# Query and key columns laid out dimension-major, and the stacks copied from the parts inside SBUF

## The chip, the cores and the metric

The kernel runs on one core of a Trainium2 chip. The metric is the device time of one execution in microseconds (us). Before the change the median of three runs is 3096.14 us (3092.87 to 3097.87).

## What is computed

The reference runs four blocks over 32 batch items of 256 rows by 256 features, each on the layer-normalised `x` and added to `x` with the tanh of a gate:

```python
x = x + tanh(g_xattn[0]) * cross_attention(norm(x), ctx, mask)             # layer 0
x = x + tanh(g_ffn[0])   * gated_recurrence(norm(x))                       # over the items, in layer 0's pass
x = x + tanh(g_xattn[1]) * cross_attention(norm(x), ctx, probs, mask)      # layer 1
x = x + tanh(g_ffn[1])   * (self_attention(norm(x)) + top2_experts(norm(x)))  # layer 2
```

Each attention has 16 heads of 16 dimensions. Queries are `x @ wq + bq`; keys and values come from a context of 120 rows in layers 0 and 1, and from the same 256 rows in layer 2. Scores are `q . k / 4`, masked in layers 0 and 1 (clipped in layer 0), and go through a softmax over the keys, which layer 1 multiplies by given probabilities and normalises again. All data are float32.

## The kernel before

Three passes ("layers" 0, 1 and 2) go over the 32 items, one item a step. The steps are a software pipeline that is written out by hand for every engine (`steps`, line 326): in one step, item m has its scores and probabilities made, item n = m + 1 has queries, keys and values made, item l = m - 1 is projected and stored, and item p = m + 2 is normalised. Each engine runs its own list in program order; they meet at semaphores. The names that end in `_ready`, `_made`, `_loaded` or `_stored` count, and `at(L, n)` is the count after item n of layer L, or the start count for n < 0. Each pass begins with two steps that only fill the pipeline, and passes are separated by a barrier (`layer_end`).

Scores need more than the precision of one pass of TensorE over rounded numbers, so each query and key is split into a high part, rounded to the matmul's type, and a low part, the rest. `high` (line 623, ScalarE) writes the high part of the item from PSUM into `qhl` or `khl` with the bias; `low` (line 827, VectorE) writes the low part. Both are [128 partitions, part, 2, tokens]: feature f of 256 stands in partition f mod 128, half f // 128. A head's 16 features stand side by side, so two heads ("a pair", j) fill 32 partitions.

The scores of two heads are made by one matmul with a contraction over 96 rows: for each of the two heads (`par`), three groups of 16 rows, so that high x high, high x low and low x high add up. The operands are `q_stack` [96 rows, slot, 8 pairs, 256 queries] and `k_stack` [96 rows, slot, 8 pairs, 2 heads, keys]; in `k_stack` the rows of one head are zero in the columns of the other, set once at the start. Both have two slots, for item m and item n. So the data must move from 128 partitions (features) to 16 partitions (dimensions of a head) with the pairs side by side. Before, this goes through DRAM, all on the SyncE (SP) queue: `store_parts` (line 407) writes the four parts of item n to `q_d` and `k_d` as each gets ready, and `load_stacks` (line 412) waits until the four have landed and the slot is free (`scores_made` of item n - 2), then issues 12 loads, 6 for q and 6 for k, each to 16 partitions: 128 KB for queries, 60 KB for keys in layers 0 and 1, and 128 KB in layer 2.

TensorE first makes the scores with the queries in the rows for their maxima (`tops`, line 1218), which VectorE reads; the first of item m waits for `stack_loaded`, that is for its 12 loads. It then turns the maxima (`shifts`), and makes the scores a second time, keys in the rows (`stacked`, line 1259), for ScalarE's exponentials. In between stand the projections, the recurrence and the experts. `queries` comes after five of the eight `tops` of layers 0 and 1 and after seven of the sixteen of layer 2, and `keys` after that; `high` waits for the queries and, since it overwrites `qhl`, for `parts_stored` of the item before.

Behind the loads the SP queue holds the stores of `x2` (layer 1), `y` and the recurrence's output. GpSimd's queue loads x, context and masks on the same DMA engines. In layer 2 ScalarE issues one copy inside SBUF, 32 rows of shifts to 4 partitions of `q_stack` (`move_shifts`, line 668).

Of the kernel before, what the change touches and what calls it, by code (L numbers as in the profile page):

```python
# [7 lines left out]
F32 = mybir.dt.float32  # L8
F32R = mybir.dt.float32r
# [6 lines left out]
P = 128  # L16
D = 256
KT = D // P
S = 256
# [57 lines left out]
def flamingo_block(nc, io, out, B):  # L77
    ctx = ExitStack()
    with ctx:
# [14 lines left out]
        q_d = [nc.dram_tensor(f"q_d{L}", [B, 2, D, S], F32, kind="Internal").ap() for L in range(3)]  # L94
        k_d = [nc.dram_tensor(f"k_d{L}", [B, 2, D, S2 if L < 2 else S], F32, kind="Internal").ap() for L in range(3)]
# [67 lines left out]
        k_stack = sb("k_stack", [P, 2, PAIRS, 2, S], F32R)  # L163
# [76 lines left out]
        parts_stored = signal("parts_stored", 64, 64, 64)  # L240
# [162 lines left out]
        def _(sp):  # L403
# [3 lines left out]
            def store_parts(L, n, part, hl, ready, dst, N):  # L407
                sp.wait_ge(ready.sem, ready.at(L, n))
                sp.dma_start(dst[n, part].rearrange("(m p) t -> p m t", p=P),
                             hl[:, part, :, 0:N].bitcast(F32)).then_inc(parts_stored.sem, 16)  # L410

            def load_stacks(L, slot, n):

                sp.wait_ge(parts_stored.sem, parts_stored.at(L, n))
                sp.wait_ge(scores_made.sem, scores_made.at(L, n - 2))
                for stack, src, order in ((q_stack, q_d[L], (0, 0, 1)), (k_stack, k_d[L], (0, 1, 0))):
                    for par in range(2):
                        for i, part in enumerate(order):
                            rows = slice((3 * par + i) * HD, (3 * par + i + 1) * HD)
                            dst = stack[rows, slot] if stack is q_stack else stack[rows, slot, :, par, 0:KN[L]]  # L420
                            sp.dma_start(dst.bitcast(F32),  # L421
                                         src[n, part].rearrange("(j a d) t -> a d j t", a=2, d=HD)[par])\
                              .then_inc(stack_loaded.sem, 16)
# [5 lines left out]
            def body(L, slot, m, n, l, r, p):  # L429
                if n is not None:  # L430
                    for part, ready in ((0, qh_ready), (1, ql_ready)):
                        store_parts(L, n, part, qhl, ready, q_d[L], S)
                if n is not None:
                    for part, ready in ((0, kh_ready), (1, kl_ready)):
                        store_parts(L, n, part, khl, ready, k_d[L], KN[L])
                    load_stacks(L, 1 - slot, n)
                if L == 1 and p is not None:
                    sp.wait_ge(x2_ready.sem, x2_ready.at(1, p))
                    sp.dma_start(tokens(x2_d[p]), x2[:]).then_inc(x2_stored.sem, 16)
                if l is not None:  # L440
                    store_y(L, l)
                if r is not None:
                    sp.wait_ge(hx_ready.sem, hx_ready.at(0, r))
                    sp.dma_start(tokens(hx_d[r]), hx[:]).then_inc(hx_stored.sem, 16)
# [168 lines left out]
        def _(act):  # L613
# [9 lines left out]
            def high(L, n, made, ready, part, bk, b, N):  # L623

                act.wait_ge(made.sem, made.at(L, n))
                act.wait_ge(parts_stored.sem, parts_stored.at(L, n - 1))
                for k in range(KT):
                    act.activation(part[:, 0, k, 0:N], work[:, bk, k * S:k * S + N], ACT.Identity,  # L628
                                   bias=col[f"{b}{L}"][:, k:k + 1]).then_inc(ready.sem, 1)
# [141 lines left out]
        def _(dve):  # L771
# [308 lines left out]
            for L in range(3):  # L1080
# [14 lines left out]
                if L == 0:  # L1095

                    dve.memset(k_stack[STACK:STACK + 2, :, :, 0, :].bitcast(F32), 1.0).then_inc(shift_rows_set, 1)
                    dve.memset(k_stack[STACK:SHIFTED, :, :, 1, :].bitcast(F32), 1.0).then_inc(shift_rows_set, 1)
                    dve.wait_ge(shift_rows_set, 2)
                    dve.memset(k_stack[STACK:STACK + 2, :, :, 1, :].bitcast(F32), 0.0).then_inc(shift_rows_set, 1)  # L1100
# [16 lines left out]
        def _(pe):  # L1117
# [100 lines left out]
            def tops(L, slot, m, u):  # L1218
# [9 lines left out]
                if L < 2:  # L1228
# [3 lines left out]
                    for a in range(2):  # L1232
                        j = 2 * jj + a
                        ins = mm(score[:, u % 2, a * 2 * S2:(a + 1) * 2 * S2].rearrange("p (h k) -> p h k", h=2),
                                 q_stack[0:STACK, slot, j, t * P:(t + 1) * P], k_stack[0:STACK, slot, j, :, 0:S2],
                                 start=False, stop=True)
                else:
                    t, j = divmod(u, PAIRS)
                    ins = mm(score[:, u % 2, :], q_stack[0:STACK, slot, j, t * P:(t + 1) * P],
                             k_stack[0:STACK, slot, j].rearrange("p a k -> p (a k)"))  # L1240
# [18 lines left out]
            def stacked(L, slot, u):  # L1259
# [4 lines left out]
                for par in range(2):  # L1264
                    ins = mm(score[0:kq, u % 2, par * S:(par + 1) * S],
                             k_stack[0:depth, slot, j, par, kt * P:kt * P + kq], q_stack[0:depth, slot, j, :],
# [270 lines left out]
def _layout(i):  # L1537
# [24 lines left out]
    z["earlier"] = np.tril(np.ones((E, E), np.float32), -1).reshape(-1)  # L1562
    for n in ("bq0", "bk0", "bq1", "bk1", "bq2", "bk2", "bf", "bi", "bc", "in_c"):
        z[n] = z[n].reshape(KT, P).T
# [16 lines left out]
```

## Time and profile before

| | before |
|---|---|
| median of 3 runs | 3096.14 us |
| the profiled execution | 3094.41 us, span 3092.5 us |
| granted TensorE clock, mean | 0.978 |
| TensorE matmul / weight load busy | 2754.9 us (89%) / 2121.7 us (69%) |
| VectorE / ScalarE / GpSimd busy | 2018.3 / 1267.6 / 1038.5 us |
| DMA moved | 346.31 MB, of it 124.78 MB written to DRAM and 219.56 MB read |
| DMA queue of SyncE and its like (q1) | 316528 packets, 250.53 MB, 44.7% of 16 engines |
| stack loads | 576 of q, 576 of k |

The span is from the first to the last instruction; the execution's own time has 1.9 us around it. A busy share is a mean over three passes that differ: layer 0 runs to about 1,080 us, layer 1 from there to 1,940, layer 2 to the end. Times in the rows below are microseconds from the start of the span. PE is TensorE's matmul, PEld its weight load, DVE VectorE, ACT ScalarE, POOL GpSimd, SPq the SyncE queue.

### The profile page before, as it was taken

How to read it: one execution, taken by the hardware profiler on the slowest of the kernel's cores; microseconds unless marked ns; L12 is line 12 of the kernel's file. 1: busy time of each engine (PE TensorE's matmuls, PEld its weight loads, DVE VectorE, ACT ScalarE, POOL GpSimd, SP SyncE). 2: the span in 40 equal slices, each digit the busy share in tenths (PEclk: the TensorE clock that was granted, in tenths of full speed). 3: DMA queues.
4: the chain of work that ended last, by engine and by line, in shares of the span. 5: the costliest groups of instructions: out<-in, count | busy, mean ns of one | idle time of the engine just before them, and what ended most of it. 6: DMA issues, size and time to landing. Idle time of an engine off the chain costs nothing.

```text
span 3092.5 us, 63605 instructions
## 1 busy us (share of the span) xinstructions
PE 2754.9 (89%) x19784; PEld 2121.7 (69%) x19784; DVE 2018.3 (65%) x4484; ACT 1267.6 (41%) x2724; POOL 1038.5 (34%) x1176
## 2 busy tenths in 40 slices
PE   2899899899899866999999999499999999999998
PEld 2677787787777754776776776366766676666765
DVE  4666656656656635777777776466666666666665
ACT  1333333333333322343343343155555555555554
POOL 2233433433433334444444442122222222222221
PEclk8999999999999988999999999699999999999999
DMA  5554454554454406777778775455455545655562
GB/s 139 109 107 93 105 109 92 105 105 96 103 105 97 82 28 130 166 160 158 164 161 162 162 159 112 97 103 109 89 103 103 105 92 103 106 100 96 103 104 58
DMA packets 350829, 346.31 MB, mean 112 GB/s; under 512 B 119112, under 2 KB 328176, under 8 KB 350640
## 3 DMA queue, kind: packets, MB, share of 16 engines
q1 hardware_dynamic: 316528, 250.53, 44.7%
q0 software_dynamic: 30288, 92.08, 10.6%
q10 hardware_dynamic: 3952, 2.93, 0.4%
q8 instruction: 34, 0.56, 0.1%
q14 instruction: 27, 0.22, 0.0%
HBM read 219.56 MB, written 124.78 MB: 111 GB/s over the span
## 4 chain that ended last, share of the span: by engine, by line
PE 72%; DVE 13%; issue 8%; DMA 3%; ACT 2%; POOL 2%; SPq 1%; DVEq 0%; ACTq 0%; POOLq 0%
PE score L1122 25%; PE dense L1122 20%; PE work L1122 13%; PE o_ps L1122 10%; DVE top L856 6%; DVE qhl L831 2%; PE work L1134 2%; DMA k_stack<-k_d 1%; PE dense L1360 1%; SPq L421 1%; DVE score L883 1%; PE work L1252 1%; DVE xn L823 1%; ACT probs L652 1%; ACT att_n L718 1%
## 5 line engine op out<-in xcount | busy, mean ns | idle before, releaser
L652 ACT ACTIVATE probs<-score 120x512 f32<-120x512 f32 (+1 forms) x1024 | 601.6, 599 | 765.1 <-PE score L1122 756.3
L856 DVE TENSOR_REDUCE top<-score 128x4 f32<-128x480 f32 (+1 forms) x1024 | 660.7, 669 | 367.9 <-PE score L1122 359.4
L1122 PE MATMUL score<-k_stack,q_stack 96*128 96x240 f32 (+1 forms) x1536 | 485.3, 390 | 32.6 <-DVE top L856 20.7
L1122 PE MATMUL dense<-parts_w,turned_parts 128*128 128x512 f32 (+1 forms) x1920 | 490.6, 375 | 0.5 <-DVE att L905 0.5
L1122 PE MATMUL score<-q_stack,k_stack 96*120 96x256 f32 (+1 forms) x2048 | 442.8, 304 | 1.0 <-ACT shift_t L666 0.5
L1122 PEld LDWEIGHTS score<-q_stack,k_stack 96*120 96x120 f32 (+1 forms) x2048 | 318.6, 185 | 139.8 <-issue 78.6
L883 DVE TENSOR_SCALAR score<-score 120x512 f32<-120x512 f32 x256 | 175.5, 697 | 325.6 <-PE score L1122 325.5
L1122 PEld LDWEIGHTS score<-k_stack,q_stack 96*128 96x128 f32 x1536 | 298.0, 196 | 108.7 <-DVE top L856 63.7
L1122 PEld LDWEIGHTS dense<-parts_w,turned_parts 128*128 128x128 f32 x1920 | 325.2, 189 | 57.1 <-issue 13.0
L1122 PE MATMUL dense<-turned_parts,parts_w 128*128 128x256 f32 x2304 | 311.2, 285 | 7.5 <-POOL turned_parts L503 7.5
L1122 PE MATMUL score<-shift_t,sel 128*120 128x256 f32 x1024 | 300.2, 375 | 0.0
L1122 PEld LDWEIGHTS dense<-turned_parts,parts_w 128*128 128x128 f32 x2304 | 290.8, 190 | 9.9 <-issue 4.2
L1122 PE MATMUL score<-mask_q,identb 128*128 128x480 bf16 x512 | 195.1, 381 | 91.8 <-DVE top L856 62.6
L893 DVE TENSOR_TENSOR by_layer<-probs,prob_k 120x512 f32<-120x512 f32 x256 | 208.0, 827 | 104.9 <-ACT probs L652 103.4
L561 POOL TENSOR_TENSOR rstd<-var_eps,neg_half 128x2 f32<-128x2 f32 x96 | 80.6, 839 | 561.2 <-DVE var_eps L819 561.2
L1122 PE MATMUL o_ps<-probs,vx 128*32 128x256 f32 (+1 forms) x3072 | 245.4, 391 | 0.4
L1122 PE MATMUL score<-mask_k,identb 120*120 120x512 bf16 x512 | 199.3, 389 | 8.9 <-DVE score L883 6.4
L628 ACT ACTIVATE qhl<-work,col_bq 128x256 fp32r<-128x256 f32 x192 | 80.4, 470 | 294.3 <-PE work L1122 294.3
L1122 PEld LDWEIGHTS score<-shift_t,sel 128*120 128x120 f32 x1024 | 187.9, 184 | 17.7
L1122 PEld LDWEIGHTS score<-mask_q,identb 128*128 128x128 bf16 x512 | 49.7, 97 | 168.8 <-DVE top L856 103.4
L660 ACT ACTIVATE att_t<-o_ps 128x512 f32<-128x512 f32 x192 | 104.2, 594 | 89.9 <-PE o_ps L1122 89.9
L628 ACT ACTIVATE khl<-work,col_bk 128x120 fp32r<-128x120 f32 (+1 forms) x192 | 65.9, 394 | 165.8 <-PE work L1122 165.7
(168 smaller groups left out, 4396.8 us busy)
## 6 DMA issues: line engine op xcount, KB each, us to landing
q_stack<-q_d SPq DMA_DIRECT2D x576, 128.0 KB, 4.7
q_d<-qhl SPq DMA_DIRECT2D x192, 256.0 KB, 2.2
k_stack<-k_d SPq DMA_DIRECT2D x192, 128.0 KB, 7.6
k_stack<-k_d SPq DMA_DIRECT2D x384, 60.0 KB, 6.0
x_d<-y SPq DMA_DIRECT2D x64, 256.0 KB, 2.2
x_in<-x_d POOLq DMA_DIRECT2D x64, 256.0 KB, 4.9
x_res<-x_d POOLq DMA_DIRECT2D x64, 256.0 KB, 3.3
k_d<-khl SPq DMA_DIRECT2D x64, 256.0 KB, 2.1
```

The source lines that it names most:

```text
L421: sp.dma_start(dst.bitcast(F32), src[n, part].rearrange("(j a d) t -> a d j t", a=2, d=HD)[par])\
L561: pool.tensor_tensor(rstd[:], var_eps[:], neg_half[:], ALU.pow).then_inc(rstd_ready.sem, 1)
L628: act.activation(part[:, 0, k, 0:N], work[:, bk, k * S:k * S + N], ACT.Identity, bias=col[f"{b}{L}"][:, k:k + 1]).then_inc(ready.sem, 1)
L652: act.activation(probs[0:KQ[L], u % NPR, :], score[0:KQ[L], u % 2, :], ACT.Exp, scale=SCALE)\
L660: act.activation(att_t[:, 2 * g:2 * g + 2, :], o_ps[:, g, :], ACT.Copy).then_inc(att_t_ready.sem, 1)
L718: ins = act.activation(dst, dense[:, t, a * D:(a + 1) * D], ACT.Copy, scale=comb[:, slot, t, e:e + 1])
L831: dve.scalar_tensor_tensor(part[:, 1, k, 0:N], work[:, bk, k * S:k * S + N], col[f"{b}{L}"][:, k:k + 1], part[:, 0, k, 0:N].bitcast(F32), ...
L856: dve.tensor_reduce(top[:, t, heads * j:heads * (j + 1)], score[:, u % 2, 0:heads * keys].rearrange("p (h k) -> p h k", h=heads), AX.X, AL ...
L883: dve.tensor_scalar(score[0:S2, u % 2, :], score[0:S2, u % 2, :], CLIP, -CLIP, ALU.min, ALU.max).then_inc(clipped.sem, 1)
L893: dve.tensor_tensor(probs_g[0:S2, u % NPR, :].rearrange("p (a q) -> p a q", a=2), probs[0:S2, u % NPR, :].rearrange("p (a q) -> p a q", a= ...
L1122: return pe.matmul(dst, lhs, rhs, start=start, stop=stop, skip_group_check=True)
L1134: ins = pe.transpose(dst[:, k * S + t * P:k * S + (t + 1) * P], src[:, t, k * P:(k + 1) * P], ident[:])
```

## The change

The columns of the query and key weights and biases are permuted on the host, so that feature 32 j + 16 a + d (pair j, head a of the pair, dimension d) comes out as feature 8 (16 a + d) + j. It then stands in partition 8 d + j, half a. Eight consecutive partitions hold one dimension of the eight pairs, and a group of 16 rows of a stack is the 128 partitions of one half read in order. The stores to DRAM, `parts_stored`, `q_d` and `k_d` go; `load_stacks` copies from `qhl` after `ql_ready` and from `khl` after `kl_ready`, 12 DMAs as before. `k_stack` gets the two heads outermost, with the pairs' keys packed (120 or 256 columns each). The order of the row groups in both stacks is now part by part instead of head by head. `high` waits for the stacks of the item before.

```diff
-        q_d = [nc.dram_tensor(f"q_d{L}", [B, 2, D, S], F32, kind="Internal").ap() for L in range(3)]
-        k_d = [nc.dram_tensor(f"k_d{L}", [B, 2, D, S2 if L < 2 else S], F32, kind="Internal").ap() for L in range(3)]
+        BOTH = 2 * HD
...
-        k_stack = sb("k_stack", [P, 2, PAIRS, 2, S], F32R)
+        k_stack = sb("k_stack", [P, 2, 2, PAIRS * S], F32R)
...
-            def store_parts(L, n, part, hl, ready, dst, N):
...
             def load_stacks(L, slot, n):
 
-                sp.wait_ge(parts_stored.sem, parts_stored.at(L, n))
                 sp.wait_ge(scores_made.sem, scores_made.at(L, n - 2))
-                for stack, src, order in ((q_stack, q_d[L], (0, 0, 1)), (k_stack, k_d[L], (0, 1, 0))):
...
+                sp.wait_ge(ql_ready.sem, ql_ready.at(L, n))
+                for par in range(2):
+                    for i, part in enumerate((0, 1, 0)):
+                        at = BOTH * i + HD * par
+                        sp.dma_start(q_stack[at:at + HD, slot].bitcast(F32), qhl[:, part, par, :].bitcast(F32))\
+                          .then_inc(stack_loaded.sem, 16)
+                sp.wait_ge(kl_ready.sem, kl_ready.at(L, n))
+                for par in range(2):
+                    for i, part in enumerate((0, 0, 1)):
+                        at = BOTH * i + HD * par
+                        sp.dma_start(k_stack[at:at + HD, slot, par, 0:PAIRS * KN[L]].bitcast(F32),
+                                     khl[:, part, par, 0:KN[L]].bitcast(F32)).then_inc(stack_loaded.sem, 16)
...
             def body(L, slot, m, n, l, r, p):
                 if n is not None:
-                    for part, ready in ((0, qh_ready), (1, ql_ready)):
-                        store_parts(L, n, part, qhl, ready, q_d[L], S)
-                if n is not None:
-                    for part, ready in ((0, kh_ready), (1, kl_ready)):
-                        store_parts(L, n, part, khl, ready, k_d[L], KN[L])
                     load_stacks(L, 1 - slot, n)
...
             def high(L, n, made, ready, part, bk, b, N):
 
                 act.wait_ge(made.sem, made.at(L, n))
-                act.wait_ge(parts_stored.sem, parts_stored.at(L, n - 1))
+                act.wait_ge(stack_loaded.sem, stack_loaded.at(L, n - 1))
...
-                                 q_stack[0:STACK, slot, j, t * P:(t + 1) * P], k_stack[0:STACK, slot, j, :, 0:S2],
+                                 q_stack[0:STACK, slot, j, t * P:(t + 1) * P], k_stack[0:STACK, slot, :, j * S2:(j + 1) * S2],
...
-                    ins = mm(score[:, u % 2, :], q_stack[0:STACK, slot, j, t * P:(t + 1) * P],
-                             k_stack[0:STACK, slot, j].rearrange("p a k -> p (a k)"))
+                    ins = mm(score[:, u % 2, :].rearrange("p (a k) -> p a k", a=2),
+                             q_stack[0:STACK, slot, j, t * P:(t + 1) * P], k_stack[0:STACK, slot, :, j * S:(j + 1) * S])
...
-                             k_stack[0:depth, slot, j, par, kt * P:kt * P + kq], q_stack[0:depth, slot, j, :],
+                             k_stack[0:depth, slot, par, j * KN[L] + kt * P:j * KN[L] + kt * P + kq], q_stack[0:depth, slot, j, :],
...
+    by_row = np.arange(D).reshape(PAIRS, 2 * HD).T.reshape(-1)
+    for L in range(3):
+        for n in "qk":
+            z[f"w{n}{L}"], z[f"b{n}{L}"] = z[f"w{n}{L}"][:, by_row], z[f"b{n}{L}"][by_row]
```

## Rows read from the trace of the kernel before

**Rows 1.** The page, the chain that ended last: shares of the span by engine.
```profile
PE 72%; DVE 13%; issue 8%; DMA 3%; ACT 2%; POOL 2%; SPq 1%; DVEq 0%; ACTq 0%; POOLq 0%
```

**Rows 2.** Waits of TensorE: who waited for whom, us in total, times, longest.
```profile
PE score L1122 <- DVE top L856: 83.3, 190, 1.6
...
PE score L1122 <- DMA k_stack<-k_d: 37.5, 6, 14.5
```

**Rows 3.** Timeline of TensorE: start, us, engine, line, operation, [idle before <- releaser].
```profile
60.16 0.58 PE L1122 MATMUL score<-mask_q,identb 128*128 128x480 bf16 x1 [14.49 <-DMA k_stack<-k_d]
...
1187.80 0.58 PE L1122 MATMUL score<-mask_q,identb 128*128 128x480 bf16 x1 [12.08 <-DMA k_stack<-k_d]
...
1212.45 0.38 PE L1122 MATMUL score<-mask_q,identb 128*128 128x480 bf16 x1 [1.16 <-DMA k_stack<-k_d]
...
1237.97 0.37 PE L1122 MATMUL score<-mask_q,identb 128*128 128x480 bf16 x1 [1.02 <-DMA k_stack<-k_d]
...
1261.34 0.37 PE L1122 MATMUL score<-mask_q,identb 128*128 128x480 bf16 x1 [0.29 <-DMA k_stack<-k_d]
...
1993.02 1.22 PE L1122 MATMUL score<-k_stack,q_stack 96*128 96x512 f32 x2 [8.41 <-DMA k_stack<-k_d]
```

**Rows 4.** Timeline of the SyncE queue, first stack loads of the three layers.
```profile
47.17 2.72 SPq L421 DMA_DIRECT2D q_stack<-q_d  x6
...
1177.20 2.71 SPq L421 DMA_DIRECT2D q_stack<-q_d  x6
...
1978.51 2.71 SPq L421 DMA_DIRECT2D q_stack<-q_d  x6
```

**Rows 5.** Timeline of VectorE, the low parts of each layer's first item.
```profile
43.12 0.88 DVE L831 SCALAR_TENSOR_TENSOR qhl<-work,col_bq,qhl 128x256 fp32r<-128x256 f32 x2 [6.70 <-ACT qhl L628]
...
1173.17 0.88 DVE L831 SCALAR_TENSOR_TENSOR qhl<-work,col_bq,qhl 128x256 fp32r<-128x256 f32 x2 [6.32 <-ACT qhl L628]
...
1973.20 0.88 DVE L831 SCALAR_TENSOR_TENSOR qhl<-work,col_bq,qhl 128x256 fp32r<-128x256 f32 x2 [3.96 <-ACT qhl L628]
...
1975.44 0.88 DVE L831 SCALAR_TENSOR_TENSOR khl<-work,col_bk,khl 128x256 fp32r<-128x256 f32 x2 [1.36 <-ACT khl L628]
```

**Rows 6.** DMA view of layer 2, 1979 to 1993.1, in 40 equal slices.
```profile
DMA  0588999999999999999999999999999999996780
GB/s 0 142 244 186 174 169 102 113 151 107 116 148 105 119 151 105 110 148 113 108 154 110 108 154 105 108 154 113 108 148 113 108 151 113 151 209 81 116 267 23
```

**Rows 7.** The page, DMA issues: count, KB each, us from issue to landing.
```profile
q_d<-qhl SPq DMA_DIRECT2D x192, 256.0 KB, 2.2
```

**Rows 8.** DMA view of 3066 to 3070, in 40 equal slices.
```profile
GB/s 0 0 0 0 0 0 0 0 0 0 0 0 0 0 0 0 0 0 0 0 0 61 51 61 82 72 0 0 0 0 0 0 0 0 0 0 0 0 0 0
```

**Rows 9.** Timeline of TensorE's weight loads, after the shift copy.
```profile
3069.76 0.30 PEld L1122 LDWEIGHTS score<-q_stack,k_stack 100*128 100x128 f32 x2 [0.32 <-DMA q_stack<-shift_t]
```

**Rows 10.** Timeline of GpSimd, the mask of layer 0's first item.
```profile
41.53 0.39 POOL L553 TENSOR_SCALAR mask_q<-mask_i 128x240 bf16<-128x240 int32 x1 [2.48 <-DMA mask_ti<-in_mask_t]
```

**Rows 11.** Timeline of a later step of layer 1, three engines.
```profile
1290.54 0.86 DVE L831 SCALAR_TENSOR_TENSOR qhl<-work,col_bq,qhl 128x256 fp32r<-128x256 f32 x2
...
1295.88 2.78 SPq L421 DMA_DIRECT2D q_stack<-q_d  x6
...
1307.61 0.37 PE L1122 MATMUL score<-mask_q,identb 128*128 128x480 bf16 x1
...
1308.05 0.38 PE L1122 MATMUL score<-mask_q,identb 128*128 128x480 bf16 x1
```

**Rows 12.** Windows: stretch, its us, TensorE busy (count), granted clock, DMA share, GB/s.
```profile
1212.40:1238.00 25.60, 23.32 (x175) 0.93 0.64 124
...
1261.30:1284.40 23.10, 21.82 (x176) 1.00 0.77 165
```

**Rows 13.** Timeline of TensorE in layer 2, scores and the matmuls behind them.
```profile
2030.84 0.39 PE L1122 MATMUL score<-k_stack,q_stack 96*128 96x512 f32 x1
...
2031.07 0.86 PE L1122 MATMUL dense<-parts_w,turned_parts 128*128 128x512 f32 x3
```

More of the change, by code:

```diff
@@ L239, in flamingo_block @@
         res_loaded = signal("res_loaded", 16, 16, 16)
-        parts_stored = signal("parts_stored", 64, 64, 64)
         stack_loaded = signal("stack_loaded", 192, 192, 192)
@@ L405, in _ @@
                 sp.dma_start(dst, src).then_inc(first_in, 16)
-            def store_parts(L, n, part, hl, ready, dst, N):
-                sp.wait_ge(ready.sem, ready.at(L, n))
-                sp.dma_start(dst[n, part].rearrange("(m p) t -> p m t", p=P),
-                             hl[:, part, :, 0:N].bitcast(F32)).then_inc(parts_stored.sem, 16)
             def load_stacks(L, slot, n):
-                sp.wait_ge(parts_stored.sem, parts_stored.at(L, n))
                 sp.wait_ge(scores_made.sem, scores_made.at(L, n - 2))
-                for stack, src, order in ((q_stack, q_d[L], (0, 0, 1)), (k_stack, k_d[L], (0, 1, 0))):
[L417 to L423, printed above, removed]
+                sp.wait_ge(ql_ready.sem, ql_ready.at(L, n))
[10 more added lines that the diff above has]
+                                     khl[:, part, par, 0:KN[L]].bitcast(F32)).then_inc(stack_loaded.sem, 16)
             def store_y(L, l):
@@ L1095, in _ @@
                 if L == 0:
-                    dve.memset(k_stack[STACK:STACK + 2, :, :, 0, :].bitcast(F32), 1.0).then_inc(shift_rows_set, 1)
-                    dve.memset(k_stack[STACK:SHIFTED, :, :, 1, :].bitcast(F32), 1.0).then_inc(shift_rows_set, 1)
+                    dve.memset(k_stack[STACK:STACK + 2, :, 0].bitcast(F32), 1.0).then_inc(shift_rows_set, 1)
+                    dve.memset(k_stack[STACK:SHIFTED, :, 1].bitcast(F32), 1.0).then_inc(shift_rows_set, 1)
                     dve.wait_ge(shift_rows_set, 2)
-                    dve.memset(k_stack[STACK:STACK + 2, :, :, 1, :].bitcast(F32), 0.0).then_inc(shift_rows_set, 1)
+                    dve.memset(k_stack[STACK:STACK + 2, :, 1].bitcast(F32), 0.0).then_inc(shift_rows_set, 1)
                     dve.wait_ge(later_in, 16 * len(later))
```

## The prediction

> **What bounds the kernel now.** I read the page first, then the waits of TensorE, then the timeline around each wait that ends on a stack load. The chain that ended last is 72% TensorE and 3% DMA [rows 1], so a change to the DMAs is worth only what TensorE waits for them. The waits put a number on that: TensorE stood 37.5 us before score matmuls until a stack load had landed, in 6 waits, the longest 14.5 us; its 83.3 us for the maxima of VectorE have nothing to do with the stacks [rows 2]. The six are in the timeline [rows 3]: the first scores of layer 0 (14.49 us), of layer 1 (12.08), of layer 2 (8.41), and the second to fourth item of layer 1 (1.16, 1.02, 0.29). They add up to 37.45. In all other steps the stacks land while TensorE still has work. So the change can win in six places, and could lose in some ninety steps only if the copies become so slow that they no longer fit.
>
> **What is removed.** Per batch item four stores (q high, q low, k high, k low), their landing, and the wait of the SyncE queue for it. Before, the first stack load is issued at 47.17 (layer 0), 1177.20 (layer 1) and 1978.51 (layer 2) [rows 4]. Now the q copies wait for q low alone, and VectorE has finished that at 43.12 + 0.88 = 44.00, 1173.17 + 0.88 = 1174.05 and 1973.20 + 0.88 = 1974.08 [rows 5]. With 0.05 us for the queue to react, the first copy goes out 3.1 us earlier in layer 0, 3.1 in layer 1 and 4.4 in layer 2. The k copies come after six q copies, 2.7 us of issue [rows 4], and k low ends at 1975.44 + 0.88 = 1976.32 in layer 2 [rows 5]: it is there before the sixth q copy has been issued, so their own wait costs nothing in a fill. SyncE issues 12 DMAs instead of 16; what is queued behind them (y, and x2 in layer 1) only goes earlier.
>
> **What a copy costs.** This decides the size. The trace of before has 12 loads of the same bytes in the same pieces (1 KB; 480 B for the keys of layers 0 and 1) to the same groups of 16 partitions, but from DRAM. From first issue to TensorE's start the twelve took 60.16 - 47.17 = 13.0 us in layer 0, 10.6 in layer 1, 14.5 in layer 2 [rows 3, 4]. They don't go at the pace of issue (6 in 2.7 us): between 1981 and 1992 of layer 2 the DMA view repeats 108, 154, 105 GB/s every three slices of 0.35 us, one load of 128 KB per 1.06 us or 124 GB/s, with the engines 90% busy [rows 6]. Stores to DRAM of 256 KB landed in 2.2 us [rows 7], so the engines can do more; what these loads have in common is the 16 partitions on the writing side. The one copy inside SBUF that before has, the shift rows of layer 2 (32 KB, 32 partitions onto 4), shows packets from 3068.1 to 3068.6 and releases TensorE at 3069.76 [rows 8, 9]. So its data took at most 1.66 us with the completion in it: 4 partitions with 8 KB each, the same 8 KB per partition as in a 128 KB copy. That is near the 1.06 us of a load plus a completion, and it is from SBUF.
>
> So I take a copy at the price of the load that it replaces, 1.06 us for 128 KB. The bounds: at best the 0.5 us in which the packets of the shift copy went (that is the pace of issue, 0.46 us); at worst 1.66 us, were none of that time completion, 1.57 times the load.
>
> The Trainium skill (SBUF — State Buffer, Door 1) says that DMA bandwidth depends on how many of 16 ports the partitions reach; 16 consecutive partitions reach 4. The 124 GB/s above are in line with a quarter of the port peak given there, 436 GB/s, and a bit over it (109). By that rule the source doesn't matter, the copies are no faster than the loads, and the sum is the one below.
>
> The keys of layers 0 and 1 are now packed at 480 B instead of starting each 2 KB apart. The Trainium skill (DMA: Bandwidth & Descriptors, How a descriptor splits into AXI transactions) has a piece that does not start on a 256 B boundary cut into one more transaction; most of the 480 B pieces would then go as three instead of two. That speaks against the change: as an estimate half as much again on six copies of about 0.5 us, 1.5 us in each of two fills, and the sum below would be 10 instead of 13.1. No row shows it.
>
> **The sum.** Same service, earlier start:
> - layer 0: 3.1 us. Nothing else is late: the mask of the first item is made at 41.53 + 0.39 [rows 10], and TensorE has stood since 45.67.
> - layer 1, first item: 3.1 us. TensorE then still waits about 9 us.
> - layer 1, second to fourth item: copies go out when q low is ready, not after k's stores have landed; in the steady step that is 1291.45 instead of 1295.88, 4.4 us [rows 11]. All three waits, 2.5 us, go. What comes next is TensorE's own work: with no DMA wait a step takes 23.1 us, (1307.61 - 1261.34) / 2, and these took 24.65, 25.52 and 23.37 [rows 3, 11]. The windows show the granted clock at 0.93 from 1212.40 to 1238.00 and 1.00 two steps later [rows 12]; if that dip goes with the stall, another 1.3 us is won. I count it as nothing, since the long idle before the first scores remains.
> - layer 2: 4.4 us of the 8.41; TensorE's own work there ended at 1984.6.
>
> Together 3.1 + 3.1 + 2.5 + 4.4 = 13.1 us. The profiled execution took 3094.41 (span 3092.5 and 1.9 around it) and is 1.7 under the median 3096.14. 3094.4 - 13.1 = 3081.3; against the median 3083.
>
> **What costs nothing, and why.** ScalarE now waits, before it overwrites a part, for the stacks of the item before and not for the stores. Behind that wait stand its exponentials, but q is made by TensorE only after the first scores of that very item, which wait for the same count: it never ends later; were it not covered, it would cost the time that a stack is late. The scores read the keys of two heads 8 KB apart in two runs. In layers 0 and 1 they already do (two runs of 120): a mask of 480 columns and two such matmuls start 0.44 us before the next mask, 0.46 ns a column [rows 11]; the single run of 512 in layer 2 gives way after 0.23 us, 0.45 ns a column [rows 13]. So the bounds are zero and some 0.01 us on 512 matmuls, 5 us; I take zero, as both rows are at the same rate. The memsets and the permuted weights are the same work. Reads and writes of DRAM that go give nothing, since nothing on the path waits for them.
>
> **Rivals.**
> (a) The copies run at the pace of issue, as the packets of the shift copy suggest. For: DRAM may have been the slow side. Then the stacks are in 12 x 0.46 + 2.2 = 7.7 us after q low: gains 8.4, 6.0, 2.5, and all 8.4 of layer 2 (1981.8 is before 1984.6): 25.3 us, 3071. Against: that copy released TensorE a whole microsecond after its last packet [rows 8, 9].
> (b) Reading the parts takes ports or engine time that the writes need, and a copy takes a quarter longer. The stacks' own service (6 x 1.06 + 6 x 0.5 = 9.4 us in layers 0 and 1, 12 x 1.06 = 12.7 in layer 2) grows by 2.3, 2.3 and 3.2 in the three fills: 13.1 - 7.8 = 5.3 us won, 3091, not to be told from no change. For: both sides are now SBUF. Against: the shift copy, whose 1.66 us leave 0.3 for the completion at that price [rows 9].
> (c) The same at 1.6 times, at the worst bound, and this is slower. Place: the steady step of layer 1, where q low is ready at 1291.40 and the next scores start at 1307.61 [rows 11], 16.2 us. First byte and completion take 1.5 of them (10.6 and 14.5 less 9.4 and 12.7, on average), so it decides from 14.7 / 9.4 = 1.56 times. At 1.6 the stacks are late by 0.4 us in 30 steps (11 us), and the three fills lose 0.6 x 31.5 - 10.6 = 8 us: 19 us slower, 3115; at 2 times already 4 us a step and over 120 us. Against: the shift copy bears this price only with no time for its completion.
>
> **Chances.** Forecast 0.64, its own range 3079 to 3087 (all of the alignment cost of keys, some of the scores' 5 us; on the other side the 1.3 us of clock and less contention with the other loads). (a) 0.13, (b) 0.14, (c) 0.09. What a measurement of this kernel can tell from no change is about 0.2%, 6 us. The forecast wins more than that but for 0.03 of it; so faster 0.61 + 0.13 = 0.74, within 0.2% 0.03 + 0.14 = 0.17, slower 0.09. The range for 8 in 10 goes into (a) and (b): 3069 to 3091.
>
> **What would show it.** Right: first copy issued 0.05 us after q low in each fill; first scores of the three layers at about 57.0, 1181.6 (3.1 earlier twice) and 1980; waits on the stacks reduced to three, about 11.4, 9 and 4 us; 1.06 us from copy to copy of 128 KB; steady steps unchanged, 23.1 us in layer 1. Wrong: landings of 2 to 3 us per copy with no backlog (a); a backlog longer than 14.5 us in layer 2 (b); stack waits in every step of layer 1 (c); or a steady step that is longer without a DMA wait, which would be the scores' two runs.

## The result: slower by 2.5%, and the profile after

The changed kernel takes 3170.83 us (median of 4 runs, 3165.89 to 3177.15) against 3097.01 for the kernel before (4 runs, 3092.87 to 3102.23). The ratio is 1.0246, 95% interval 1.0227 to 1.0264: 74 us slower by the medians and 76 by the ratio, where 13 us faster were predicted. The profiled execution has a span of 3164.1 us and a mean granted clock of 0.972.

From the page of the changed kernel: the chain's shares by engine (answers [rows 1]), the DMA queues (name, packets, MB, share of 16 engines), and DRAM traffic.

```profile
q1 hardware_dynamic: 212080, 167.67, 37.6%
...
q10 hardware_dynamic: 3952, 2.93, 0.5%
...
HBM read 95.31 MB, written 41.94 MB: 43 GB/s over the span
...
PE 68%; DVE 13%; issue 8%; DMA 7%; ACT 2%; POOL 1%; SPq 1%; DVEq 0%; ACTq 0%; POOLq 0%
```

The SyncE queue moves a third less, DRAM traffic, read and written, is down from 344 to 137 MB, and yet DMA on the chain went from 3% to 7%. The waits of TensorE in the changed kernel (who waited for whom, us in total, times, longest) say for which DMA; they answer [rows 2]:

```profile
PE score L1113 <- DVE top L847: 83.8, 192, 1.6
...
PE score L1113 <- DMA q_stack<-shift_t: 53.9, 31, 2.9
...
PE score L1113 <- DMA k_stack<-khl: 27.3, 3, 11.5
```

The third line is as forecast in its count: three stack waits are left of six, 27.3 us of 37.5 (some 24 were forecast). The second is new. It is not a load of the stacks: it is the one small copy that layer 2 had all along, the shift rows (`move_shifts`, ScalarE's queue), for which TensorE waits before the second scores of an item. Now it waits in 31 steps, 1.7 us each.

Timeline of the changed kernel, the fills (first copies, and the first scores with the idle time before them; answers [rows 3, 4]):

```profile
44.69 3.90 SPq L412 DMA_DIRECT2D q_stack<-qhl  x6
...
57.80 0.58 PE L1113 MATMUL score<-mask_q,identb 128*128 128x480 bf16 x1 [11.51 <-DMA k_stack<-khl]
...
1174.39 3.77 SPq L412 DMA_DIRECT2D q_stack<-qhl  x6
...
1186.60 0.58 PE L1113 MATMUL score<-mask_q,identb 128*128 128x480 bf16 x1 [10.61 <-DMA k_stack<-khl]
...
1968.40 3.77 SPq L412 DMA_DIRECT2D q_stack<-qhl  x6
...
1984.08 1.22 PE L1113 MATMUL score<-k_stack,q_stack 96*128 96x512 f32 x2 [5.22 <-DMA k_stack<-khl]
```

Layer 2's first scores start at 1984.08 instead of 1993.02, so up to there the change had won 8.9 us. From there to the end of the span it was 1099.5 us before (3092.5 - 1993.02) and is 1180.0 now: all of the loss, 80.5 us, lies in layer 2. One of its steps, before and after. Timeline of the kernel before:

```profile
2041.13 3.27 SPq L409 DMA_DIRECT2D k_d<-khl  x2
...
2044.31 0.67 ACTq L671 DMA_DIRECT2D q_stack<-shift_t  x1
...
2046.18 2.90 SPq L421 DMA_DIRECT2D q_stack<-q_d  x6
...
2047.93 0.40 PE L1122 MATMUL score<-q_stack,k_stack 100*128 100x256 f32 x2
```

Timeline of the changed kernel:

```profile
2289.58 3.83 SPq L412 DMA_DIRECT2D q_stack<-qhl  x6
...
2295.13 4.00 SPq L418 DMA_DIRECT2D k_stack<-khl  x6
...
2295.48 0.66 ACTq L662 DMA_DIRECT2D q_stack<-shift_t  x1
...
2300.95 0.48 PE L1113 MATMUL score<-q_stack,k_stack 100*128 100x256 f32 x2 [1.74 <-DMA q_stack<-shift_t]
```

Before, the shift copy went out at 2044.31, the first stack load 1.9 us later, and TensorE began the second scores 3.6 us after the issue, without a wait. The round trip through DRAM, which the change removes, was what kept the loads out of the shift copy's way. Now six q copies go out 5.9 us ahead of it and six k copies beside it, and TensorE, which could begin at 2299.21 (3.7 us after the issue), begins at 2300.95. The step's chain (start, us, what) has it as one piece:

```profile
2295.09 0.36 ACT shift_t L657
2295.48 5.24 DMA q_stack<-shift_t
2300.95 0.48 PE score L1113 x2
```

The 31 waits are 53.9 of the 80.5 us. Another part shows in the windows (stretch, length, PE busy, ..., granted clock, DMA share, GB/s). The kernel before, then the changed one:

```profile
2300.00:2500.00 200.00, 192.42 (x1247) 139.08 (x1246) 137.61 (x334) 106.67 (x245) 47.53 (x45) 1.00 0.53 98
```

```profile
2300.00:2500.00 200.00, 184.28 (x1142) 130.26 (x1143) 122.83 (x303) 101.24 (x227) 45.95 (x44) 0.95 0.46 64
```

TensorE stood 1.7 us in each step, and the granted clock went from 1.00 to 0.95 in this window, so part of each step ran at the lower of the two levels (1.2 GHz for 2.4). In all of layer 2, 13 steps of the changed kernel take 37.4 to 37.6 us, with a granted clock of 0.95; the other 17 full ones take mostly 36.1, with a clock of 1.00. The wait is mostly 1.7 us in both kinds. Before, a step took 34.1.

### The profile page after: what moved, and what is told of

Read it like the earlier page. It is cut to its first block, busy times and chain, and to the rows that moved or that the text cites. A ratio compares the mean times of both kernels' runs of the same rounds, so it can differ in the third digit from the quotient of the medians.

```text
span 3164.1 us, 61280 instructions
## 1 busy us (share of the span) xinstructions
PE 2782.4 (88%) x19784; PEld 2132.5 (67%) x19784; DVE 2020.7 (64%) x4484; ACT 1271.7 (40%) x2724; POOL 1038.6 (33%) x1176
## 3 DMA queue, kind: packets, MB, share of 16 engines
q1 hardware_dynamic: 212080, 167.67, 37.6%
## 4 chain that ended last, share of the span: by engine, by line
PE 68%; DVE 13%; issue 8%; DMA 7%; ACT 2%; POOL 1%; SPq 1%; DVEq 0%; ACTq 0%; POOLq 0%
PE score L1113 26%; PE dense L1113 18%; PE work L1113 12%; PE o_ps L1113 10%; DVE top L847 6%; DMA q_stack<-shift_t 5%; DVE qhl L822 2%; PE work L1125 1%; DVE score L874 1%; ACT probs L643 1%; PE work L1243 1%; DVE by_layer L884 1%; DVE xn L814 1%; DMA k_stack<-khl 1%; DVE shift_hl L868 0%
## 5 line engine op out<-in xcount | busy, mean ns | idle before, releaser
L1113 PE MATMUL score<-q_stack,k_stack 96*120 96x256 f32 (+1 forms) x2048 | 451.9, 309 | 55.0 <-DMA q_stack<-shift_t 53.9
L1113 PE MATMUL dense<-parts_w,turned_parts 128*128 128x512 f32 (+1 forms) x1920 | 499.1, 380 | 0.5 <-DVE att L896 0.5
L1113 PE MATMUL work<-w_wo,att_n 128*128 128x256 f32 x512 | 132.5, 381 | 0.7 <-ACT att_n L667 0.7
```

The source lines that it names most:

```text
L1113: return pe.matmul(dst, lhs, rhs, start=start, stop=stop, skip_group_check=True)
```

## The experiments

All edits are to the changed kernel unless said. "Length of layer 2" is from its first scores to the end of the span in the profiled execution; it was 1099.5 us before the change and 1180.0 after.

**Hold all copies for the shift copy.**

```diff
             def load_stacks(L, slot, n):
 ...
+                if L == 2:
+                    sp.wait_ge(shift_moved.sem, shift_moved.at(2, n - 1))
                 sp.wait_ge(ql_ready.sem, ql_ready.at(L, n))
```

> In layer 2 the 12 copies of item n wait until the shift copy of item m has landed; all else as after the change. Theory (the shift copy of layer 2 lands late because the q and k copies now run beside it): TensorE's waits on the shift copy, 53.9 us, fall under 5 us and the steps of layer 2 go back from 36.1 to 37.6 us to about 34.2; the stacks start at about 2013.7 in a step whose next scores begin at 2028.5 and need some 15, so up to 0.4 us a step may be lost to them: 3086 to 3100 us. Rival 1 (copies out of SBUF slow the engines or the ports whenever they run): steps stay above 35 us, 3120 or more. Rival 2 (the scores of layer 2 read keys in two runs 8 KB apart and are slower by themselves): steps stay at 36 us, 3140 or more.

3098.47 us, ratio 1.0019 (1.0009 to 1.0028); layer 2 took 1112.2 us. The waits on the shift copy are gone, and the stacks are late in their place:

```profile
PE score L1115 <- DMA k_stack<-khl: 36.8, 34, 11.4
```

34 waits: three fills, which were 27.3 us in the changed kernel, and 31 steps, some 0.3 us each. So the collision is the loss, and holding all twelve copies until the landing is a little too late for them.

**The shift copy on the SyncE queue, between q and k copies.**

`load_stacks` is split into its two halves, the copy stands between them, and ScalarE's `move_shifts` goes.

```diff
-                    load_stacks(L, 1 - slot, n)
+                    load_queries(L, 1 - slot, n)
+                if L == 2 and m is not None:
+                    sp.wait_ge(shift_t_ready.sem, shift_t_ready.at(2, m))
+                    sp.dma_start(q_stack[STACK:SHIFTED, slot].bitcast(F32), shift_t[0:2 * H, :].bitcast(F32))\
+                        .then_inc(shift_moved.sem, 16)
+                if n is not None:
+                    load_keys(L, 1 - slot, n)
...
-                    move_shifts(slot, m)
```

> In layer 2 the SyncE queue issues the shift copy itself, behind the six q copies and ahead of the six k copies, and ScalarE issues none. Theory: the shift copy waits for the rest of the q copies alone, so TensorE waits for it 0 to 0.5 us a step, and the stacks land some 8 us before they are needed: 3083 to 3100 us. Rival 1: reading SBUF slows it as before, 3130 or more. Rival 2: 3140 or more.

3111.68 us, ratio 1.0059 (1.0043 to 1.0076), slower than the 3083 to 3100 expected; layer 2 took 1126.4 us.

```profile
PE score L1120 <- DMA q_stack<-shift_t: 19.9, 31, 1.9
```

Two thirds of the wait go, 0.6 us a step stays: TensorE still begins some 4.3 us after the copy's issue. The copy is behind the q copies, and the k copies follow right behind it.

**No shift copy.** Its four contraction rows are left out of the second scores, and TensorE waits for `shift_t` instead.

```diff
-                    move_shifts(slot, m)
 ...
-                depth = SHIFTED if L == 2 else STACK
+                depth = STACK
 ...
-                    pe.wait_ge(shift_moved.sem, shift_moved.at(2, m))
+                    pe.wait_ge(shift_t_ready.sem, shift_t_ready.at(2, m))
```

> Leaves out the shift copy of layer 2 and its rows of the contraction (the exponentials of layer 2 go without the shift by the maximum); the q and k copies run as after the change. Theory: no wait on the shift copy, steps of layer 2 at 34.0 us or a little under, 3078 to 3090 us. Rival 1, if the copies slow only the shift copy: the same; if they slow anything else of layer 2: above 3110. Rival 2: 3140 or more.

3083.01 us, ratio 0.9971 (0.9961 to 0.9981); layer 2 took 1099.2 us, as before the change. Only the fills are left among its stack waits:

```profile
PE score L1110 <- DMA k_stack<-khl: 27.4, 3, 11.5
```

With the victim gone, the twelve copies cost layer 2 nothing, and what is left is the fills' gain, 9.0 us (0.0029 x 3093).

**The same copies from DRAM.** In layer 2 the stacks are loaded at the same moments and in the same pieces from a tensor in DRAM that is written once, at the end of layer 1, with one item's query parts: a stand-in for the data, so layer 2 does not compute what the reference does. The k copies are changed in the same way.

```diff
+            def from_dram(part, par):
+                return stand_in[part].rearrange("(j a d) t -> a d j t", a=2, d=HD)[par]
 ...
-                        sp.dma_start(q_stack[at:at + HD, slot].bitcast(F32), qhl[:, part, par, :].bitcast(F32))\
+                        sp.dma_start(q_stack[at:at + HD, slot].bitcast(F32), from_dram(part, par) if L == 2 else qhl[:, part, par, :].bitcast(F32))\
```

> The stacks of layer 2 are loaded at the same moments as after the change and in the same pieces, but from a DRAM tensor written once at the end of layer 1 (so layer 2 attends with the same stand-in queries and keys for every item). Theory (it is the moment, not the source): the shift copy is late again, TensorE waits 1 to 2 us a step, 3140 to 3175 us. Rival 1 (it is the source inside SBUF): the wait goes, 3085 to 3100 us. Rival 2: 3140 or more, without a wait on the shift copy.

3211.67 us, ratio 1.0383 (1.0361 to 1.0406), beyond the 3140 to 3175 expected; layer 2 took 1228.1 us.

```profile
PE score L1125 <- DMA q_stack<-shift_t: 79.8, 31, 3.7
```

That the copies read SBUF is not to blame: loads from DRAM at that moment are worse still (2.6 us a step; why worse was not tested). What hurts is when they go.

**Hold the k copies only.**

```diff
+                if L == 2:
+                    sp.wait_ge(shift_moved.sem, shift_moved.at(2, n - 1))
                 sp.wait_ge(kl_ready.sem, kl_ready.at(L, n))
```

> Only the six k copies of layer 2 wait for the landing of the shift copy; the six q copies go out as in the changed kernel, 5.9 us ahead of the shift copy. Theory (backlog of the q copies): six copies need about 6 x 1.06 + 1 = 7.4 us, so the last of them still hold the DMA engines when the shift copy is issued; it lands about 4.3 us after its issue as in shift_between, and TensorE waits 0.5 to 0.7 us in each of 31 steps: about 20 us of shift waits, steps of about 35 us, 3105 to 3113. No stack wait in layer 2's steps, since only six copies are left behind the landing. Rival (it is the k copies, issued beside the shift copy, that hold it up): landing within 2.6 us, no shift wait, steps of 34.1 to 34.2, 3085 to 3090.

3101.52 us, ratio 1.0022 (1.0013 to 1.0032); layer 2 took 1114.3 us. Its wait and one step in the timeline:

```profile
PE score L1115 <- DMA q_stack<-shift_t: 6.9, 28, 0.8
```

```profile
2516.35 3.81 SPq L412 DMA_DIRECT2D q_stack<-qhl  x6
...
2522.27 0.65 ACTq L664 DMA_DIRECT2D q_stack<-shift_t  x1
...
2526.20 0.48 PE L1115 MATMUL score<-q_stack,k_stack 100*128 100x256 f32 x2 [0.20 <-DMA q_stack<-shift_t]
```

Between the two: the q backlog alone leaves 0.2 us a step where 0.5 to 0.7 had been expected. So most of the 1.7 us comes from the k copies that are issued with the shift copy, on top of the backlog. The wait does not show all of the lateness: TensorE begins 3.9 us after the issue, for 3.6 before the change, and layer 2 is 14.8 us longer where the waits add up to 6.9.

**Three q copies early, nine copies held.**

```diff
                 for par in range(2):
+                    if L == 2 and par == 1:
+                        sp.wait_ge(shift_moved.sem, shift_moved.at(2, n - 1))
                     for i, part in enumerate((0, 1, 0)):
```

> In layer 2 three q copies go out at q low, the other three and the k copies wait for the landing of the shift copy. Theory (backlog): three copies need 3 x 1.06 + 1 = 4.2 us and are through 1.7 us ahead of the shift copy, which then lands 2.4 us after its issue; nine copies are left behind it, and since twelve were 0.25 us late in hold_all, nine are about 3 us early: no shift wait, no stack wait, steps of 34.1 to 34.2 us, 3085 to 3090. Rival (any q copy shortly ahead delays the shift copy, whatever the backlog): shift waits as in shift_between, 0.6 us a step, 3105 to 3113.

3088.70 us, ratio 0.9981 (0.9972 to 0.9991); layer 2 took 1100.0 us. No wait on the shift copy and none on the stacks but the fills: three copies are through by the time the shift copy is issued, nine are few enough to be in time. So copies that went out shortly ahead do no harm once they are through; what is still outstanding does.

**Copies in the order of the parts, k held.** Four q high copies after `qh_ready`, two q low after `ql_ready`; then k alike.

```diff
+                sp.wait_ge(qh_ready.sem, qh_ready.at(L, n))
+                for part, groups in ((0, (0, 2)), (1, (1,))):
+                    if part == 1:
+                        sp.wait_ge(ql_ready.sem, ql_ready.at(L, n))
+                    for i in groups:
+                        for par in range(2):
 ...
+                sp.wait_ge(kh_ready.sem, kh_ready.at(L, n))
+                if L == 2:
+                    sp.wait_ge(shift_moved.sem, shift_moved.at(2, n - 1))
```

> The copies are put in the order of the parts: four of q high as soon as ScalarE has written q high, two of q low after q low, then k high and k low; in layer 2 the k copies wait for the landing of the shift copy. Theory (backlog): the first copy goes out 1.7 us earlier than q low, 7.6 us ahead of the shift copy, so the six q copies are through when it is issued; no shift wait, steps of 34.1 to 34.2. The three fills each start up to 0.9 to 1.7 us earlier with the same service: 3 to 5 us less than early3, 3081 to 3086. Rival (the fills are bound by k, or by the issue): the fills gain nothing, 3085 to 3090; if the backlog is longer than reckoned, shift waits of 0.2 to 0.6 us a step remain, 3092 to 3108.

3078.81 us, ratio 0.9951 (0.9937 to 0.9965): faster than both kernels, by 15 us than the one before, and a little faster than the 3081 to 3086 expected. Layer 2 took 1099.3 us, and the three fills shrank to:

```profile
PE score L1121 <- DMA k_stack<-khl: 22.5, 3, 9.6
```

One step of its timeline shows the order that makes room:

```profile
2496.85 3.80 SPq L415 DMA_DIRECT2D q_stack<-qhl  x6
...
2504.47 0.64 ACTq L670 DMA_DIRECT2D q_stack<-shift_t  x1
...
2507.37 3.80 SPq L426 DMA_DIRECT2D k_stack<-khl  x6
...
2508.03 0.40 PE L1121 MATMUL score<-q_stack,k_stack 100*128 100x256 f32 x2
```

The six q copies begin 7.6 us ahead of the shift copy, which lands within 2.9 us (the k copies, which wait for it, go out at 2507.37), before TensorE wants it at 2508.03.

**The same without the hold.** The two held lines above are taken out again.

```diff
-                if L == 2:
-                    sp.wait_ge(shift_moved.sem, shift_moved.at(2, n - 1))
```

> high_first without the wait for the shift copy in layer 2: k high goes out when ScalarE has written it, some 3 us ahead of the shift copy. Theory (any copies under way or issued beside it delay the shift copy): two or three k copies are ahead of it and the others are issued beside it; it lands 4.5 to 5.2 us after its issue, TensorE waits 1 to 1.7 us in each of 31 steps, 3125 to 3160. Rival (the order of the parts alone is what high_first wins by, and its wait is not needed): no shift wait, 3077 to 3081.

3287.30 us, ratio 1.0632 (1.0614 to 1.0649): beyond the worst that I expected. Layer 2 took 1309.4 us.

```profile
PE score L1119 <- DMA q_stack<-shift_t: 127.7, 31, 4.5
```

The k copies go out at k high, from 3.2 us ahead of the shift copy on: when it is issued, four of them have been issued and the fifth is being issued. One step of the timeline, and the DMA view of it (queue, packets, MB, share of 16 engines) for 2528 to 2529 (one line) and 2529 to 2530:

```profile
2521.74 4.05 SPq L424 DMA_DIRECT2D k_stack<-khl  x6
...
2524.90 0.64 ACTq L668 DMA_DIRECT2D q_stack<-shift_t  x1
...
2532.72 0.77 PE L1119 MATMUL score<-q_stack,k_stack 100*128 100x256 f32 x2 [4.08 <-DMA q_stack<-shift_t]
```

```profile
q1 hardware_dynamic: 135, 0.12, 112.5%
...
q1 hardware_dynamic: 116, 0.10, 96.5%
q10 hardware_dynamic: 18, 0.02, 16.1%
```

The 36 packets of the shift copy are those of q10. For 4.6 us after its issue there is none, only the SyncE queue's q1 at full engines; they come between 2529.4 and 2530.7, among packets of q1. In the copies-in-order kernel all 36 come between 2505.7 and 2506.3, from 1.3 us after the issue on, as they do in the kernel before with idle engines. In this run the small copy waits behind most of what the other queue was given before it.

**TensorE kept busy in the wait.** Copies as in the changed kernel; five matmuls whose results are overwritten stand between `shift_t` and the wait.

```diff
+                    pe.wait_ge(shift_t_ready.sem, shift_t_ready.at(2, m))
+                    pe.wait_ge(tops_read.sem, tops_read.at(2, m))
+                    for _ in range(5):
+                        mm(score[:, 0, :].rearrange("p (a k) -> p a k", a=2),
+                           q_stack[0:STACK, slot, 0, 0:P], k_stack[0:STACK, slot, :, 0:S])
                     pe.wait_ge(shift_moved.sem, shift_moved.at(2, m))
```

> The changed kernel, with five matmuls whose results are overwritten put on TensorE between shift_t and the wait for the shift copy in each item of layer 2; the copies are as in the changed kernel. It asks how much of layer 2's loss of 80 us is the granted clock after the wait, and how much the wait of 54 us itself. Theory (about 26 us are the clock): the waits shrink as the matmuls fill them, the second scores start at the same place of the step, and the clock in 2300:2650 is back at 1.00 instead of 0.95 to 0.97; steps of 36.0 us throughout instead of 36.06 and 37.6, 3140 to 3150. Rival (the clock does not hang on these waits, or the longer steps have another cause): steps stay at 36.06 and 37.6, 3168 to 3178.

3147.58 us, ratio 1.0167 (1.0153 to 1.0181); layer 2 took 1160.0 us. One step of its timeline and the window:

```profile
2513.73 0.50 PE L1113 MATMUL score<-q_stack,k_stack 100*128 100x256 f32 x2 [0.37 <-DMA q_stack<-shift_t]
```

```profile
2300.00:2500.00 200.00, 191.77 (x1242) 136.44 (x1241) 126.53 (x308) 106.10 (x243) 48.61 (x46) 1.00 0.45 64
```

The shift copy is as late as in the changed kernel (its first packet comes 2.3 us after the issue in both), but the clock stays at 1.00 in this window and the 37.6 us steps are gone: they take 35.9. So of the loss of layer 2 some 60 us (1160.0 - 1099.5) are lateness and 20 (1180.0 - 1160.0; by the ratios 0.0079 x 3094 = 24) a clock that fell because TensorE stood. The 60 are more than the 53.9 us of waits: in the changed kernel TensorE begins 1.9 us later after the issue than before (5.43 and 3.56 in a typical step), of which 1.7 show as a wait.

**The kernel before, twice more.** A doubt about layer 0: the changed kernel had won 2.4 us at the first scores of layer 0 and had lost them again when layer 1 began.

> The kernel before, profiled once more, for one question: from the first scores of layer 0 to q low of layer 1's first item it took 1113.9 us, with the granted clock at 1.00 up to 1100; eight kernels with the copies, the same in layer 0, took 1113.5 to 1118.7, mean 1116.7, and seven of them show a clock of 0.86 to 0.95 between 1060 and 1100. Theory (the clock at the end of layer 0 varies between executions, whichever the kernel): a second profile of before may fall anywhere in 1113.5 to 1119. Rival (the copies lengthen layer 0): it is again 1113.5 to 1114.5 with a clock of 1.00.

> The kernel before, profiled a third time, for the same question as before_again. Theory: anywhere in 1113.5 to 1119. Rival: 1113.5 to 1114.5 with a clock of 1.00 up to 1100.

They took 3095.30 and 3097.19 us, one run each. From the first scores of layer 0 to q low of layer 1's first item, 59.08 to 1178.25 is 1119.2 us, and 59.12 to 1176.60 is 1117.5, against 1113.9 in the profile that the prediction was made from. From 1075 to 1100, at the end of layer 0, these two have a clock of 0.86 and 0.93, where the first had 1.00. The three average 1116.9 us, the eight with the copies 1116.7. So the 2.8 us by which layer 0 seemed longer with the copies are execution to execution: the profile of before was at the short end.

These two profiles also show how much a fill varies. First scores of layers 0 and 1 and the later waits of layer 1's first items, in the first of the two and then in the second:

```profile
59.08 0.58 PE L1122 MATMUL score<-mask_q,identb 128*128 128x480 bf16 x1 [12.91 <-DMA k_stack<-k_d]
...
1191.78 0.58 PE L1122 MATMUL score<-mask_q,identb 128*128 128x480 bf16 x1 [11.86 <-DMA k_stack<-k_d]
...
1216.75 0.38 PE L1122 MATMUL score<-mask_q,identb 128*128 128x480 bf16 x1 [1.29 <-DMA k_stack<-k_d]
```

```profile
59.12 0.58 PE L1122 MATMUL score<-mask_q,identb 128*128 128x480 bf16 x1 [13.94 <-DMA k_stack<-k_d]
...
1190.75 0.58 PE L1122 MATMUL score<-mask_q,identb 128*128 128x480 bf16 x1 [12.48 <-DMA k_stack<-k_d]
...
1215.94 0.58 PE L1122 MATMUL score<-mask_q,identb 128*128 128x480 bf16 x1 [1.81 <-DMA k_stack<-k_d]
```

The wait of layer 0 is up to 1.6 us shorter than in the first profile, and of the three small waits of layer 1 one is left that is over 1 us.

## Why the prediction was wrong

**The step that failed** is the sentence that ends the first part: the change "could lose in some ninety steps only if the copies become so slow that they no longer fit". It looked at what waits for the copies and never at what the copies, issued earlier, are in front of. The same in the next part: what is queued behind on SyncE "only goes earlier". ScalarE's copy is on another queue, shares the engines, and landed later. Its price was 1.7 us of waiting in 31 steps, and the clock: +80.5 us. None of the rivals had it; the slower one, (c), with a chance of 0.09, was about slow copies in layer 1, where no stack waits at all are left after the first.

It could have been read. The prediction used the shift copy as a yardstick for a copy's price, and one of its rows shows TensorE's weight load released by that very copy at 3069.76, with idle engines [rows 9]. The copy's issue stands in the same timeline of the kernel before:

```profile
3066.85 0.64 ACTq L671 DMA_DIRECT2D q_stack<-shift_t  x1
```

That is 2.9 us from issue to release. In the step above it had 3.6 us until TensorE wanted it, so 0.7 us of slack. The stack transfers moved from 1.9 us behind that issue to 5.9 ahead of it; at 1.06 us each, the six of q alone are still under way when it is issued, and those of k are issued beside it. What should have been drawn is one steady step of *layer 2*, with all DMA issues of all queues at their new places; the prediction drew one of layer 1 only [rows 11].

**Part by part:**
- First copy 0.05 us after q low: 44.61 to 44.69, 1174.32 to 1174.39, 1968.31 to 1968.40, so 0.07 to 0.09. Right.
- Same service as the loads: from first copy to first scores 13.1, 12.2 and 15.7 us, against 13.0, 10.6 and 14.5 in the profile that the prediction used, and 12.3, 10.7 and 14.4 on average over the three profiles of before. So the copies took 0.8, 1.5 and 1.3 us longer: this term was mis-sized. The issue itself became longer: six in 3.8 us, where six loads took 2.7 [rows 4]. That this is the cause is argued, not shown. The Trainium skill (DMA: Bandwidth & Descriptors, How a descriptor splits into AXI transactions) has the unaligned 480 B pieces of keys cut into more transactions; the trace does not bear out a price: from 1300 to 1900 us, in layer 1, the 60 KB copies land 5.6 us after their issue (median), the loads 6.0, and layer 2's fill, with 1 KB pieces, is longer too. The loads of before had keys packed at 480 B as well, on the side that they read (`k_d`).
- Fills, each measured from q low to first scores: 16.2 to 13.2, 13.8 to 12.3 and 18.9 to 15.8 us, that is 3.0, 1.5 and 3.2 for 3.1, 3.1 and 4.4. Against the average of the three profiles of before (15.5, 13.8 and 18.9) it is 2.3, 1.5 and 3.1.
- Three small waits of layer 1 gone, 2.5 us: gone, but in the later profiles of before only one of over 1 us stood there. From the first scores to those of the fourth item it was 73.54 us, then 72.4 and 72.9; in the changed kernel it is 69.33 (1186.60 to 1255.93), in the seven others with the same copies in layer 1 70.3 to 70.5. So some 2.5 us are won. The 4.2 against the first profile look like the clock's share, which the prediction counted as nothing, but the seven others do not show it.
- Steady step of layer 1: 23.1 to 23.2 us, and no waits on stacks in it; right, and with it rival (c) fell. Rival (a) fell with the fills: 12.3 to 15.8 us after q low, where it had 7.7. Rival (b), copies a quarter slower, had about half of its size: 0.8, 1.5 and 1.3 us more, where it had 2.3, 2.3 and 3.2.
- The scores' two runs cost nothing: layer 2 took 1099.2 us without the shift copy, and 1099.3 with it in the copies-in-order kernel, for 1099.5.
- The sum: with layer 2's loss taken out, 9.0 us (0.0029 x 3093) in one kernel and 5.9 in the other (no shift copy, three early). The terms as measured, 2.3 + 1.5 + 2.5 + 3.1 = 9.4, agree with the first of the two; the 13.1 were too many by the slower service, 0.8 + 1.5 + 1.3 = 3.6. Both times (3083.01 and 3088.70) are within the 3069 to 3091 given.

## What to carry to other kernels

Before a transfer is moved earlier, list every DMA of every queue that is issued in the stretch it moves into, and for each one how late it may land; here a small copy on another queue waited behind a backlog as if it stood in line. A slow path can be holding a needed distance: where it is removed, put the distance back as an explicit wait, and use the time that was won ahead of the critical copy. And a single short idle per step is to be priced with its clock: here 1.7 us of standing cost another 1.5 us in 13 of 30 steps, 0.6 to 0.8 on average.

## What the runs showed of the hardware

- Time from the shift copy's issue until it had landed, 32 KB to 4 partitions: 2.9 us with the engines idle (what waits for it starts), 3.9 behind six q copies, 5.5 with q copies ahead and k copies beside, 7.8 with four to five k copies ahead (to TensorE's start, in the last three). Its first packet comes 1.3 us after the issue in the first two, 2.3 in the third and 4.6 in the fourth. The Trainium skill (DMA: Bandwidth & Descriptors, Queues, rings and completion order) says that each DMA engine takes the queues that it has work for in turn, a packet at a time. The trace of the last case agrees once the small copy's packets go (2529.4 to 2530.7, its 36 among some 130 of the other queue), but for the 4.6 us before there are none of them and 601 of the other's. Where the copy stood in that time, in the engines' queues or ahead of them, no run shows. The Trainium skill (DMA: Bandwidth & Descriptors, Issuing engines are not separate DMA queues) also says that DMAs of all issuing engines share the 16 engines and interleave; on the sharing the trace agrees (96.5% and 16.1% of the engines for the two queues, from 2529 to 2530).
- Issuing a DMA that reads SBUF in 128 partitions and writes 16 took SyncE 0.63 us (3.8 for six), reading DRAM 0.45 (2.67 for six in the stand-in kernel), with the same bytes.
- The granted clock fell to 0.95 over 200 us with a stand of 1.7 us in each step of 37.6, to 0.92 (2300 to 2650 in the kernel without the hold) with one of 4, and was at 1.00 (2300 to 2500) where the stand was filled but for 0.4 us. In other steps of the changed kernel the clock stayed at 1.00 with the same 1.7 us; what decides between the two stays open.
